# Layernorm's application moved from VectorE to ScalarE in the passes of a graph-network stack

**Profile.** How to read it: one execution, slowest core, us unless ns; L and a number is a source line. 1 busy time by engine, 2 the same in 40 slices (tenths; PEclk the granted TensorE clock), 3 DMA queues, 4 the chain that set the end, 5 groups by cost and what they waited for, 6 DMA issues and landing times. The chain is left out here.

```text
span 2500.7 us, 35849 instructions
## 1 busy us (share of the span) xinstructions
PE 2366.2 (95%) x12704; PEld 1941.9 (78%) x12704; DVE 2097.4 (84%) x2829; ACT 1571.3 (63%) x1839; POOL 335.4 (13%) x322
## 2 busy tenths in 40 slices
PE   8999899999999999999999699999999599999997
PEld 3454788777788888888888579888888488888886
DVE  6575899999988888888898788888887689999995
ACT  5565677666677767677677465665665365555554
POOL 0000010335200000000043311111111301111111
PEclk9999999999999999999999899999999799999999
DMA  9867699999999989999999634444443444444440
GB/s 378 306 248 289 261 353 354 349 352 355 362 379 380 363 332 342 343 376 382 363 343 345 254 111 150 138 142 143 142 143 104 161 137 144 143 143 143 143 126 14
DMA packets 111507, 627.32 MB, mean 251 GB/s; under 512 B 12832, under 2 KB 15392, under 8 KB 54048
## 3 DMA queue, kind: packets, MB, share of 16 engines
q1 hardware_dynamic: 104304, 610.31, 67.4%
q0 software_dynamic: 4992, 14.69, 1.7%
q10 hardware_dynamic: 2096, 0.79, 0.1%
HBM read 615.25 MB, written 10.49 MB: 250 GB/s over the span
## 5 line engine op out<-in xcount | busy, mean ns | idle before, releaser
L583 DVE TENSOR_TENSOR low_ring<-raw_ring,high_ring 128x2048 fp32r<-128x2048 f32 x384 | 874.5, 2290 | 123.7 <-ACT high_ring L993 119.5
L993 ACT ACTIVATE high_ring<-raw_ring 128x2048 fp32r<-128x2048 f32 x384 | 735.4, 1916 | 258.2 <-PE psum L433 249.0
L431 PE MATMUL psum<-high_ring,xs 128*128 128x512 f32 x1536 | 609.4, 397 | 20.1 <-DVE low_ring L583 20.1
L433 PE MATMUL psum<-high_ring,xs 128*128 128x512 f32 x1536 | 600.4, 391 | 0.0
L432 PE MATMUL psum<-low_ring,xs 128*128 128x512 f32 x1536 | 600.3, 391 | 0.0
L1115 ACT ACTIVATE pt_h<-psum 128x512 fp32r<-128x512 f32 x512 | 295.2, 597 | 350.2 <-PE psum L540 341.6
L498 PE MATMUL psum<-pt_h,xs 128*128 128x256 f32 x2048 | 423.2, 290 | 5.4 <-DVE pt_l L921 4.9
L921 DVE TENSOR_TENSOR pt_l<-psum,pt_h 128x512 fp32r<-128x512 f32 x512 | 341.6, 688 | 97.4 <-ACT pt_h L1115 95.2
L431 PEld LDWEIGHTS psum<-high_ring,xs 128*128 128x128 f32 x1536 | 289.4, 188 | 88.8 <-DVE low_ring L583 21.0
L498 PEld LDWEIGHTS psum<-pt_h,xs 128*128 128x128 f32 x2048 | 334.5, 190 | 21.2 <-DVE pt_l L921 17.5
L433 PEld LDWEIGHTS psum<-high_ring,xs 128*128 128x128 f32 x1536 | 289.1, 188 | 61.1
(11 more groups left out here) (128 smaller groups left out, 2021.9 us busy)
## 6 DMA issues: line engine op xcount, KB each, us to landing
raw_ring<-in_adj_t_dram SPq DMA_DIRECT2D x384, 1024.0 KB, 5.1
ring<-in_adj_dram SPq DMA_DIRECT2D x256, 512.0 KB, 3.6
ring<-in_adj_dram SPq DMA_DIRECT2D x32, 2048.0 KB, 8.5
x_d<-ys POOLq DMA_DIRECT2D x16, 256.0 KB, 5.9
xr<-x_d POOLq DMA_DIRECT2D x8, 256.0 KB, 7.1
h_d<-hy POOLq DMA_DIRECT2D x16, 128.0 KB, 2.6
hk_d<-hk POOLq DMA_DIRECT2D x16, 128.0 KB, 3.4
xt<-hk_d SPq DMA_DIRECT2D x4, 512.0 KB, 5.7
```

Source lines behind the costliest of these rows:

```text
L431: nc.tensor.matmul(o, x_high, high[:, j, :], start=(u == 0), stop=False)
L433: last = nc.tensor.matmul(o, x_low, high[:, j, :], start=False, stop=(u == NT - 1))
L583: nc.vector.tensor_tensor(flat(low_tile(T)), raw_tile(T), flat(high_tile(T)).bitcast(fp32), ALU.subtract).then_inc(low_made, 1)
L993: nc.scalar.activation(flat(high_tile(T)), raw_tile(T), ACT.Copy).then_inc(high_made, 1)
```

**Old kernel.**

| | before |
|---|---|
| time, median of 3 runs | 2497.74 us (2497.14 to 2500.86) |
| profiled execution, its time / its span | 2502.37 / 2500.7 us |
| PE / DVE / ACT / POOL busy, whole span | 95% / 84% / 63% / 13% |
| pass in, 258 to 450 us: PE / DVE / ACT busy | 187.07 / 176.23 / 134.53 us of 192 |
| pass l1, 450 to 643 us | 186.07 / 181.36 / 132.39 us of 193 |
| pass cheb2f, 1223 to 1425 us | 186.32 / 172.17 / 133.20 us of 202 |
| granted TensorE clock, whole span | 0.984 |

**Reference program.**

```python
def _layernorm(x, axis=-1, eps=1e-05):
    m = jnp.mean(x, axis=axis, keepdims=True)
    v = jnp.var(x, axis=axis, keepdims=True)
    return (x - m) / jnp.sqrt(v + eps)

x = _layernorm(x + _L0_gnn_ref(x, adj, L0_gnn_W_in, L0_gnn_W_out), axis=-1)   # two products with adj and adj.T
x = _layernorm(x + _L1_gnn_ref(L1_gnn_t, x, adj, L1_gnn_alpha, L1_gnn_W, L1_gnn_b), axis=-1)
x = _layernorm(x + _L2_gnn_ref(x, adj, L2_gnn_W0, L2_gnn_b0, L2_gnn_W1, L2_gnn_b1), axis=-1)  # two Chebyshev steps, elu
x = _layernorm(x + _L3_gnn_ref(x, adj, L3_gnn_beta1, L3_gnn_beta2), axis=-1)  # masked attention, twice
```

**Modification.** The four VectorE instructions that compute (rs - mean) * rstd for a chunk give way to one small VectorE product, nm = -mean * rstd, and to four ScalarE activations, Identity with scale rstd and bias nm, placed just before ScalarE's cast of ys. VectorE waits for ys of the chunk before at the start of its next residual stage, since rs is now read by ScalarE.

```diff
             def layernorm(c):
                 ve.wait_ge(rstd_ready, upto(LN_KINDS, c))
-                ys_free(c)
-                for t in range(TPC):
-                    last = nc.vector.tensor_scalar(ys[:, t, :], rs[:, t, :], mv[:, t, 0:1],
-                                                   rstd[:, t:t + 1], ALU.subtract, ALU.mult)
-                last.then_inc(ys_ready, 1)
+                nc.vector.scalar_tensor_tensor(nm[:, :], mv[:, :, 0], -1.0, rstd[:, :],
+                                               ALU.mult, ALU.mult).then_inc(nm_ready, 1)
@@ stage0
                 ve.wait_ge(y_ready, c + 1)
+
+                wait_some(ve, ys_ready, upto(XT_KINDS, c - 1))
@@ ScalarE
+            def normalise(c):
+                act.wait_ge(nm_ready, upto(LN_KINDS, c))
+
+                wait_some(act, xs_low, c)
+                wait_some(act, x_stored, 16 * upto_p(STORE_PASSES, c - 1))
+                if kind_of(c) == "cheb2f":
+                    wait_some(act, x_ready, upto(XT_KINDS, NCH * (c // NCH) - 1))
+                    wait_some(act, nz_ready, c % NCH)
+                else:
+                    wait_some(act, x_ready, upto(XT_KINDS, c - 1))
+                for t in range(TPC):
+                    last = nc.scalar.activation(ys[:, t, :], rs[:, t, :], ACT.Identity, scale=rstd[:, t:t + 1],
+                                                bias=nm[:, t:t + 1])
+                last.then_inc(ys_ready, 1)
+
@@ order of ScalarE
                     if c >= 2 and kind_of(c - 2) == "cheb2f":
                         if g == 1:
+                            normalise(c - 2)
                             split_high(c - 2)
...
                     if g == 6 and before in ("in", "l1", "cheb2"):
+                        if before != "cheb2":
+                            normalise(c - 1)
                         split_high(c - 1)
+            normalise(CHUNKS - 2)
             split_high(CHUNKS - 2)
             scaled(CHUNKS - 2)
             columns(CHUNKS - 2)
             elu(CHUNKS - 1)
+            normalise(CHUNKS - 1)
             split_high(CHUNKS - 1)
```

More of the change, by code:

```diff
@@ L74, in build_gnn_stack @@
         rn = sb("rn", [P, TPC])
+        nm = sb("nm", [P, TPC])
         xs0 = sb("xs0", [P, 2, NT, D], fp32r)
@@ L199, in build_gnn_stack @@
         rn_ready = sem("rn_ready")
+        nm_ready = sem("nm_ready")
         ys_ready = sem("ys_ready")
```

**After the run.** The kernel needs nearly the same time, 0.21% more.

The kernel after the change takes 2504.48 us (median of 15 runs, 2501.93 to 2508.64), the kernel before 2498.37 us (15 runs, 2497.14 to 2502.46): a ratio of 1.0021, 95% interval 1.0014 to 1.0028. The change costs about 6 us.

What follows compares the result with a forecast made beforehand. The prediction took TensorE to set the pace, waiting only 14.1 us for VectorE's low tiles, and expected no new wait. The effects summed to below 2 us either way, giving 2497.5 us, range 2493.5 to 2503.0.

Steps and rivals of the forecast that it cites:

- ScalarE's lateness: ScalarE in an l1 chunk: its cast of ys and the next high tile about 0.6 us later, 542.9 instead of 542.31.
- the low tile follow at once: VectorE, after the late high tile in l1: low tile starts near 544.9 instead of 544.46, ends near 547.2.
- TensorE is busy until 547.6: TensorE in an l1 chunk: three tiles done at 546.7 at 2.72 us each, transposes at about 547.6; no new wait.
- 1.26 us of activations: ScalarE, per chunk: four added 128x128 activations take 1.26 us, the time read from the scaling by rn.
- 1.0 us of waiting that goes: ScalarE before its cast of ys: of 2.02 us waiting for ys, 1.0 us goes.
- VectorE's freed time: VectorE in the passes: 27 us of application leaves; nothing done there can win more than TensorE's 14.1 us of waits.
- In cheb2f no new wait: Pass cheb2f: the shift is smaller against the room, since the row products follow; no size given.
- the store stood behind rn on GpSimd: End of the kernel: ys ready near 1421.0, store of x waited for until 1427.72 and also behind rn; nothing moves.
- The strongest way to slower: Activations of 0.39 us each or starting later: TensorE waits some 0.5 us in 16 to 24 chunks, about 2508 us; slower 0.15.

**Why the prediction was wrong.**

**The main cause of the 6 us.** Two delays meet at one place that had about half a microsecond of room: the low tile that TensorE's eighth tile of a chunk needs. ScalarE delivers the normalised chunk, ys, 0.73 us later than VectorE did, so its next high tile is late. In the l1 pass GpSimd's sum of the residual for the next chunk, 128x512 from two tensors in the same memory, now also falls on VectorE's split of ys (the subtraction that gives the low part of the next operand), and the split takes 2.28 us instead of 0.69. Counted from a chunk's fifth tile on TensorE, the low tile started after 5.90 us before the change and 6.81 after it, and after 6.41 with the sum left out: 0.51 us of the delay are ScalarE's and 0.40 the sum's. The first 0.51 us used the room up, so the eighth tile came only 0.07 us late without the sum (8.76 us after the fifth, against 8.69) and 0.45 late with it (9.14). An l1 chunk took 25.07 us after the change, 24.69 without the sum and 24.60 before. Where ScalarE's part had been shortened to 0.82 us, one remaining sum held a split for 1.89 us and the eighth tile still came after 8.66 us; a single case, but there the sum cost nothing while the room was free.

The sum is the largest single part. The passes grew by 5.4 us, l1 by 4.0 of them (197.03 to 201.07 us). With six of the seven sums that meet a split left out, l1 gave back 2.2 us; all seven are then worth some 2.6 us, an estimate from the six, or about half. ScalarE's lateness alone made the pass in 1.4 us longer and accounts for an estimated 0.7 us of l1 (0.09 us in each of eight chunks). The rest of l1 is not fully explained: 0.35 us of it is an idle stretch of VectorE before the moments of the seventh chunk (0.50 us instead of 0.15), which also stood in the trace with a short activation. With the application of l1 alone put back on VectorE, l1 took 196.71 us.

**How the sum holds the split.** The Trainium skill, page "SBUF — State Buffer", section "Who interferes with whom", says that a VectorE instruction with two inputs in SBUF and a GpSimd instruction that reads SBUF shut each other out for a whole instruction. The runs here agree: the split stretches by 1.6 us where the sum takes 1.31, not at all without it, and it ends 0.56 us behind the sum's end (547.10 against 546.54). The page lets the one that started first go ahead; by the records the split starts first (544.82 against 545.23) and yet is the one held, so the order can't be read from these records. It isn't VectorE's idle 0.18 us before the split that lets the sum in: with a short activation one sum started 0.03 us behind a split that followed a low tile without idle time, and that split took 1.89 us. Nor is it GpSimd's issue of the store: without the sum the issue ran from 545.01 to 545.80 over a split of 0.69 us. Why the sum issued at 542.85 in the kernel before did not hold the split at 543.86 stays open.

**The step that failed: GpSimd's sum stood at nothing.** The prediction counted what leaves VectorE and what comes to ScalarE, and asked when the next high tile comes; it let the low tile follow at once, 0.44 us late, where it came 0.91 us late. It didn't ask what a later ys would set moving: GpSimd's store waits for ys, and the sum stands behind the store in GpSimd's order. In the kernel before the sum began at 542.85, inside a low tile, and recorded 7.25 us for 1.31 us of work, so it seems to have waited for another engine; it ended at 550.10, behind an idle gap of VectorE of 1.02 us, where it cost nothing (with six of its eight sums left out the kernel before took 2498.69 us, with them 2499.27 on the same chip). That trace also holds a sign of what a meeting can cost, in the first chunk of the l1 pass: the application took 2.08 us instead of 1.11 beside a sum that ended at 466.94.

```profile
464.42 2.52 POOL L1161 TENSOR_TENSOR xr<-xs 128x512 f32<-128x512 f32 x1
...
465.70 2.08 DVE L696 TENSOR_SCALAR ys<-rs,mv,rstd 128x128 f32<-128x128 f32 x4
```

**ScalarE's lateness was the right mechanism, with its terms mis-sized.** The prediction said that the high tile comes 0.6 us later and that TensorE is busy until 547.6 with three tiles and the transposes. Its own terms, 1.26 us of activations less 1.0 us of waiting that goes, make 0.3 us and not 0.6; measured, counted from the fifth tile, the high tile came 0.73 us later. The four activations took 1.65 us, not the 1.26 of the scaling by rn, which has one operand per row instead of two: one takes 481 ns against 387. The Trainium skill, page "ScalarE: Activation LUTs", section "What ACT_TABLE_LOAD costs", gives 186 ns and 0.833 ns an element, and some 93 ns more for each operand of one value per row; the estimate from it for 128 elements, 386 ns with one and 479 ns with two, agrees with the 387 and 481 ns measured. And the room was smaller than forecast: the transposes were put at 0.9 us, and the trace shows 0.35 (546.90 to 547.25), so TensorE was free at 547.25 and a low tile at 547.2 had no room left. In the pass in, where no sum interferes, the eighth tile came 0.10 us late, most chunks grew by 0.07 to 0.20 us and the second by 0.52, 1.4 us in all (189.02 to 190.39 us). With the sum left out and a single activation of 128x512 (0.82 us) in place of the four, both passes were back, at 188.86 and 196.70 us.

**TensorE's waits before the change were no cushion.** TensorE waited 0.82 us before the fifth tile of an l1 chunk, and one could expect a delay of 0.45 us to be taken up there. The wait grew instead, to 1.12 us. With three high buffers ScalarE makes the high tile 3 of a chunk when TensorE is done with tile 0 (at 555.19 it had stood idle for 0.29 us until then); then come the low tile, the residual and the moments, and the low tile that the fifth tile needs. The wait hangs on TensorE's own progress a few tiles earlier, so what is lost at the eighth tile comes back whole at the next chunk's fifth: from the one to the other TensorE took 15.91 us before and 15.93 after.

**What held.** VectorE's freed time was worth nothing, as forecast: nothing there was waited for beyond 14.1 us, and none of that went away. Of the 23 us by which 24 applications of 1.11 us shrink to 24 products of 0.15 us, only 7.9 us show in VectorE's busy time (2097.4 to 2089.5), for one because seven splits became 1.6 us longer. In cheb2f no new wait came, as forecast (201.43 us before, 201.29 after); that the row products give the room there was not tested. At the end of the passes the store stood behind rn on GpSimd (rn ready at 1426.13 us, ys at 1426.01), and from the last low tile to the end of the wait for the store it took 21.3 us, against 21.1 before. The strongest way to slower in the prediction, activations longer than expected and a wait of some 0.5 us in each of 16 to 24 chunks, was close in size to what came in seven chunks of l1, though there mostly by another cause; in the chunks of the pass in, without the sum, it was 0.1 us. It was put at 2508 us with a chance of 0.15, and the range ended at 2503.0 us where 2504.48 was measured.

**What to carry to other kernels.**

When work leaves an engine, look at the instructions that the moved result releases, and at what those share with the freed engine: here a sum on GpSimd, off every critical path, found a new moment, stretched a VectorE instruction by 1.6 us and made the low tile behind it 0.40 us later, at a place whose room another delay had just used up. A recorded time far over the work of an instruction (7.25 us for a sum of 1.31) suggests one that waits for another engine, and one should find what it waits for before moving its neighbours. And a margin of a few tenths of a microsecond needs every term from its own rows: the four transposes (0.35 us, put at 0.9) and the four activations with two operands per row (1.65 us, put at 1.26) were each off by about the 0.4 us of room that was counted on.

**What the runs showed of the hardware that was not expected.**

- A GpSimd sum of 128x512 from two tensors, issued at 542.85 while VectorE ran a split and low tiles without idle time until 548.95, ended at 550.10 and recorded 7.25 us, and the split took its usual 0.69 us. Issued 0.41 us behind a split's recorded start it recorded 1.31 us, and the split took 2.28 us and ended 0.56 us behind the sum. Issued 0.03 us behind a split that VectorE reached without idle time it again recorded 1.31 us, and the split took 1.89 us.
- GpSimd's issue of a store, 545.01 to 545.80, lay over a VectorE split of 0.69 us and did not lengthen it.
- An activation of 128x128 from and to the same memory takes 387 ns with one operand of one value per row and 481 ns with two; four in a row take 1.26 and 1.65 us.
